# Graph aggregation with layer norm: eight neighbouring rows on a partition instead of two

## The edit

A partition holds eight neighbouring rows of a block of 1,024 instead of two of a block of 256. A half chunk is then one such block, and one DMA loads it (the last half of all stays in four). x, u and out, laid out by the same rule, move in runs of 2,048 bytes instead of 512. The runs of adj in memory stay 2,048 bytes. The words that are turned together (32 columns with the same remainder) lie eight words apart instead of two, and the two transposes of a half split its columns by q instead of by e. TensorE takes its weights by the new order.

```diff
-    E = 2
+    E = 8
...
-    adj_v = adj.rearrange("(g u p e) k -> g u p e k", u=UNITS, p=P, e=E)
+    adj_v = adj.rearrange("(g i p e) k -> g i p e k", i=HALVES, p=P, e=E)
...
-                for v in range(UH):
-                    dst = adj_in[:, (n % RING) * UH + v, :].rearrange("p (e k) -> p e k", e=E)
-                    landed = last_loaded[v] if n == LAST else adj_loaded[n % RING]
-                    sp.dma_start(dst, adj_v[g, i * UH + v, :, :, c * KC:(c + 1) * KC]).then_inc(landed, 16)
+                cols = slice(c * KC, (c + 1) * KC)
+                if n < LAST:
+                    sp.dma_start(adj_in[:, n % RING, :, :], adj_v[g, i, :, :, cols]).then_inc(adj_loaded[n % RING], 16)
+                else:
+                    for v in range(UH):
+                        rows = slice(v * PAIR, (v + 1) * PAIR)
+                        sp.dma_start(adj_in[:, n % RING, rows, :], adj_v[g, i, :, rows, cols]).then_inc(last_loaded[v], 16)
...
-                src = adj_in[:, slot * UH:(slot + 1) * UH, :].rearrange("p u (t k s e) -> p e (u t) k s", t=E, s=B, e=E)
-                dst = adj_t[:, c % 2, :].rearrange("p (k e i n r) -> p i e n k r", e=E, i=HALVES, n=TILES // HALVES, r=B)[:, i]
-                for e in range(E):
-                    last = nc.vector.transpose(dst[:, e], src[:, e])
+                src = adj_in[:, slot, :, :].rearrange("p n (q s e) -> p q n e s", s=B, e=E)
+                dst = adj_t[:, c % 2, :].rearrange("p (q e i n r) -> p i q n e r", e=E, i=HALVES, n=E, r=B)[:, i]
+                for q in range(QC):
+                    last = nc.vector.transpose(dst[:, q], src[:, q])
...
-                    w, q = divmod(j // 2, Q)
+                    q, e = divmod(j, E)
...
-                                                x_rep[part, c * (W // C) + w, q, half * D:(half + 1) * D],
+                                                x_rep[part, c // 2, (c % 2) * QC + q, e * D:(e + 1) * D],
...
-                pool.dma_start(out_v[:, g * UNITS:(g + 1) * UNITS, :],
+                pool.dma_start(out_v[:, g * HALVES:(g + 1) * HALVES, :],
```

More of the change, by code:

```diff
@@ L31, in build @@
     TILES = ROWS // P
-    UNITS = TILES // E
+    HALVES = TILES // E
     KC = 512
     C = N // KC
-    BLOCKS = KC // (B * E)
+    QC = KC // (B * E)
     J = KC // B
@@ L42, in build @@
     WS = W // STEPS
-    HALVES = 2
-    UH = UNITS // HALVES
+    UH = 4
+    PAIR = E // UH
     RING = 3
@@ L48, in build @@
     LAST = G * C * HALVES - 1
-    assert COLS == 512 and E * D == P and WS * E * D == 512 and SPAN == 2 * 512
-    adj_v = adj.rearrange("(g u p e) k -> g u p e k", u=UNITS, p=P, e=E)
+    assert COLS == 512 and E * D == 512 and HALVES == 2 and WS * E * D == 512 and SPAN == 2 * 512
+    adj_v = adj.rearrange("(g i p e) k -> g i p e k", i=HALVES, p=P, e=E)
     x_v = x.rearrange("(w p e) d -> p w (e d)", p=P, e=E)
@@ L68, in sem @@
             return ctx.enter_context(nc.semaphore(name))
-        adj_in = sb("adj_in", [P, RING * UH, E * KC])
+        adj_in = sb("adj_in", [P, RING, E, KC])
         adj_t = sb("adj_t", [P, 2, J * COLS])
@@ L129, in store_last @@
             eng.wait_ge(last_rows[b], TH)
-            w = (G - 1) * UNITS + b * UNITS // 2
-            eng.dma_start(out_v[:, w:w + UNITS // 2, :],
+            w = (G - 1) * HALVES + b
+            eng.dma_start(out_v[:, w:w + 1, :],
                           h[:, b * 512:(b + 1) * 512].rearrange("p (w f) -> p w f", f=E * D)).then_inc(last_stored[b], 16)
@@ L194, in turn_half @@
                 slot = n % RING
-                dve.wait_ge(adj_loaded[slot], (n // RING + 1) * UH * 16)
+                dve.wait_ge(adj_loaded[slot], (n // RING + 1) * 16)
                 if i == 0 and n >= 2 * HALVES:
                     dve.wait_ge(chunk_used, g * C + c - 1)
-                src = adj_in[:, slot * UH:(slot + 1) * UH, :].rearrange("p u (t k s e) -> p e (u t) k s", t=E, s=B, e=E)
-                dst = adj_t[:, c % 2, :].rearrange("p (k e i n r) -> p i e n k r", e=E, i=HALVES, n=TILES // HALVES, r=B)[:, i]
-                for e in range(E):
-                    last = nc.vector.transpose(dst[:, e], src[:, e])
+                src = adj_in[:, slot, :, :].rearrange("p n (q s e) -> p q n e s", s=B, e=E)
+                dst = adj_t[:, c % 2, :].rearrange("p (q e i n r) -> p i q n e r", e=E, i=HALVES, n=E, r=B)[:, i]
+                for q in range(QC):
+                    last = nc.vector.transpose(dst[:, q], src[:, q])
                 last.then_inc(half_turned, 1)
@@ L208, in turn_last_half @@
                     dve.wait_ge(last_loaded[v], 16)
[L209 to L212, removed]
+                    src = adj_in[:, slot, v * PAIR:(v + 1) * PAIR, :].rearrange("p t (q s e) -> p q t e s", s=B, e=E)
+                    dst = adj_t[:, (C - 1) % 2, :].rearrange("p (q e i v t r) -> p i v q t e r", e=E, i=HALVES, v=UH, t=PAIR,
+                                                             r=B)[:, HALVES - 1, v]
+                    for q in range(QC):
+                        last = nc.vector.transpose(dst[:, q], src[:, q])
                 last.then_inc(half_turned, 1)
```

## What the kernel has to compute

```python
keep = (u >= 0.1)
x_drop = x * keep / (1.0 - 0.1)
y = x + adj @ x_drop
out = (y - mean(y, -1)) / sqrt(var(y, -1) + 1e-5)
```

## The kernel as it stood

| | |
|---|---|
| median of 3 runs | 749.22 us (748.31 to 751.08) |
| the profiled execution: time, span | 750.63 us, 748.6 us |
| TensorE matmul busy | 552.2 us (74%) |
| VectorE busy | 603.8 us (81%) |
| DMA engines | mean 369 GB/s over the span |
| chain of waits | DMA 56%, VectorE 27%, SyncE's queue 11%, issue 4%, TensorE 3% |
| mean granted TensorE clock | 0.887 of full speed |

### Profiler output for the unedited kernel

One profiled execution on the slowest core, in us unless ns is written; L12 is line 12 of the kernel. 1 busy time (PEld: TensorE's weight loads), 2 busy tenths in 40 slices (PEclk: granted clock), 3 DMA queues, 4 the chain that ended last, 5 costly groups with the idle time before them and its releaser, 6 DMA issues.

```text
span 748.6 us, 18192 instructions
## 1 busy us (share of the span) xinstructions
PE 552.2 (74%) x8512; PEld 216.1 (29%) x8512; DVE 603.8 (81%) x427; ACT 25.2 (3%) x49; POOL 34.9 (5%) x36
## 2 busy tenths in 40 slices
PE   1269788687887766867888787687779787668784
PEld 0023222232333222322244232222224332223333
DVE  1588987888879987888878988788887997788875
ACT  1011100111000000000010000000000000000000
POOL 4000000000000300000000040000000040000001
PEclk9998989899989899889899988989899888999987
DMA  9999999999999999999999999999999999999951
GB/s 292 361 387 387 387 386 387 382 379 386 386 385 385 379 388 386 386 386 383 387 386 377 383 389 387 386 381 383 386 386 386 383 379 391 387 384 386 387 203 29
DMA packets 143770, 275.91 MB, mean 369 GB/s; under 512 B 8400, under 2 KB 11472, under 8 KB 143696
## 3 DMA queue, kind: packets, MB, share of 16 engines
q1 hardware_dynamic: 139792, 268.73, 97.9%
q0 software_dynamic: 1296, 4.72, 1.9%
q10 hardware_dynamic: 2608, 1.31, 0.6%
HBM read 272.63 MB, written 2.10 MB: 367 GB/s over the span
## 4 chain that ended last, share of the span: by engine, by line
DMA 56%; DVE 27%; SPq 11%; issue 4%; PE 3%; DVEq 0%
DMA adj_in<-adj 56%; DVE adj_t L201 25%; SPq L144 11%; PE acc L315 1%; PE acc L332 1%; DVE stats L226 1%; DVE mean_var L230 0%; DVE h L286 0%; PE spread L341 0%; DVE h L220 0%; DVE sums L117 0%; DVE var_eps L244 0%; DVEq L60 0%; DVEq L197 0%; DVE var_eps L233 0%
## 5 line engine op out<-in xcount | busy, mean ns | idle before, releaser
L201 DVE STREAM_TRANSPOSE adj_t<-adj_in 128x2048 f32<-128x2048 f32 x254 | 571.7, 2290 | 119.0 <-DMA adj_in<-adj 118.9
L315 PE MATMUL acc<-adj_t,x_rep 32*64 32x512 f32 x8064 | 520.5, 668 | 169.8 <-DVE adj_t L201 169.8
L315 PEld LDWEIGHTS acc<-adj_t,x_rep 32*64 32x64 f32 x8064 | 192.9, 149 | 493.2 <-issue 276.5
L375 POOL TENSOR_TENSOR rstd<-var_eps,neg_half 128x16 f32<-128x16 f32 x3 | 8.8, 2931 | 580.6 <-DVE var_eps L233 580.6
L160 ACT ACTIVATE x_rep<-spread 128x512 f32<-128x512 f32 x32 | 16.5, 602 | 157.9 <-PE spread L300 157.9
L300 PE MATMUL spread<-x_rep,sel 32*128 32x512 f32 x64 | 10.1, 702 | 15.5 <-DVE x_rep L188 15.5
L168 ACT ACTIVATE sums<-acc 128x512 f32<-128x512 f32 x12 | 6.2, 602 | 378.4 <-PE acc L315 378.4
L341 PEld LDWEIGHTS spread<-fold,sums 128*128 128x128 f32 x128 | 14.8, 192 | 6.3 <-issue 6.3
L341 PE MATMUL spread<-fold,sums 128*128 128x64 f32 x128 | 15.7, 277 | 1.0 <-DVE sums L117 1.0
L188 DVE SCALAR_TENSOR_TENSOR x_rep<-x_rep,x_sb 128x1024 f32<-128x1024 f32 x4 | 4.8, 1194 | 14.2 <-DMA x_rep<-u 14.2
L414 POOL TENSOR_TENSOR rstd<-var_eps,neg_half 128x8 f32<-128x8 f32 x2 | 3.3, 1650 | 124.7 <-DVE var_eps L244 124.7
(11 more groups left out here) (17 smaller groups left out, 17.7 us busy)
## 6 DMA issues: line engine op xcount, KB each, us to landing
adj_in<-adj SPq DMA_DIRECT2D x512, 512.0 KB, 7.9
x_sb<-x POOLq DMA_DIRECT2D x3, 512.0 KB, 12.2
x_rep<-u POOLq DMA_DIRECT2D x3, 512.0 KB, 13.8
out<-h POOLq DMA_DIRECT2D x3, 512.0 KB, 7.3
x_sb<-x ACTq DMA_DIRECT2D x1, 512.0 KB, 5.2
x_rep<-u ACTq DMA_DIRECT2D x1, 512.0 KB, 13.0
out<-h ACTq DMA_DIRECT2D x1, 256.0 KB, 2.3
out<-h SPq DMA_DIRECT2D x1, 256.0 KB, 2.3
```

The costliest lines, as they stand in the source:

```text
L201: last = nc.vector.transpose(dst[:, e], src[:, e])
L315: last = nc.tensor.matmul(acc[r][half * D:(half + 1) * D, :], x_rep[part, c * (W // C) + w, q, half * D:(half + 1) * D], adj_t[part, c % 2 ...
L375: nc.gpsimd.tensor_tensor(rstd[:, :], var_eps[:, :], neg_half[:, :], ALU.pow).then_inc(rstd_ready, 1)
```

## Forecast, written ahead of the run

It took the loads of adj to bound the kernel before, and VectorE's transposes after: 254 x 4.45 = 1,130 us, plus 10 us for the last eight, about 29 other work and about 21 waiting, gives 1,190 us, range 741 to 1,210.

## On the chip

Change in run time: +36.0%.

| | before | after |
|---|---|---|
| median | 748.76 us (4 runs) | 1018.79 us (4 runs, 1017.28 to 1019.3) |
| profiled execution: time, span | 750.63, 748.6 us | 1017.28, 1015.2 us |
| VectorE busy | 603.8 us (81%) | 990.7 us (98%) |
| TensorE matmul busy | 552.2 us (74%) | 618.3 us (61%) |
| mean granted TensorE clock | 0.887 | 0.796 |

The ratio is 1.3598, 95% interval 1.3561 to 1.3634: the kernel is 270 us slower.

A forecast was written before the change was run, and what follows sets the result against it.

The forecast's parts named there:

- the loads are the limit: Kernel before: loads of adj set the pace; VectorE transposes a half in 4.50 us, then waits about 0.9 us.
- one full step more: VectorE's transposes at 32 bytes: each element needs its own fetch, 2.11 ns an element, 4.45 us a transpose.
- 254 times the mean of one: VectorE's large transposes in the changed kernel: 254 x 4.45 = 1,130 us.
- The eight small transposes: The last eight transposes on VectorE: 10 us.
- VectorE's other work: VectorE's work besides transposes: about 29 us.
- The waits at the start and the end: VectorE waits about 21 us: 14.2 for u at the start and 7.04 for the last products.
- Joining the four load issues of a half into one: Loads of adj: four issues become one, which lies off the path, so no gain was counted.
- longer runs of x, u and out: First two slices, at 292 and 361 GB/s against 387: 2,048-byte runs remove 5.9 us of lost transfer.
- The strongest way to the other side: VectorE's reads: one stream hides its fetches at any stride, loads stay the limit, about 743 us; faster given 0.38.
- Two outcomes with little between them: Whole kernel: either the full surcharge, 1,190 us, or none, about 743 us, with little between.
- half a step: VectorE's transposes: a smaller surcharge per element would give about 910 us.

## Review

### Why the prediction was right, and which of its terms was mis-sized

The prediction said 1,190 us, with slower (0.55) as the likelier side; measured were 1,018.79 us, 36% over the kernel before. The main cause is the one it named. VectorE's transposes read words 32 bytes apart instead of 8, a transpose of 2,048 elements went from 2,290 to 3,864 ns, and VectorE took over from the loads as the limit. Two kernels show it from both sides. The changed kernel with only its reads put back to 8 bytes took 746.05 us, with transposes of 2,290 ns. The old kernel with only its reads set to 32 bytes took 1,020.96 us, with transposes of 3,872 ns.

- **In the kernel before the loads are the limit, and VectorE waits 0.9 us of the 5.40 us in which a half chunk of 2 MB lands: right.** A half now takes VectorE 7.56 us and it hardly waits for loads any more (7.7 us in all, 118.9 before).
- **Each element 32 bytes from the last takes one full step more, 2.11 ns instead of 1.055: the kind was right, the size too large.** It is 1.81 ns (from transposes of 2,048 and 512 elements, 3,864 and 1,080 ns), so 0.72 of a step. A transpose took 3.86 us, not the 4.45 forecast; over 254 of them that is 149 us of the 175 us between the forecast and the profiled span of 1,015.2 us. Nothing in the trace of before had such a read, so the size was open.
- **The transposes' time is 254 times the mean of one: slightly off.** Neighbouring transposes overlap by about 0.1 us in the profile: 254 x 3,864 ns is 981 us, but their busy time is 955.8 us. This is the other 26 us. The eight small transposes took 8.0 us, not 10, and VectorE's other work 26.9 us, not 29. The waits at the start and the end were forecast at 21 us. VectorE waited 8.6 us for u, 3.9 us for the last products and 7.7 us for early halves, and 24.5 us in all: near the forecast, but of another make-up.
- **Joining the four load issues of a half into one does nothing, as they are off the path: not contradicted.** With only the reads put back, loads ran at 385 GB/s from the third to the 38th slice of the span, as in the kernel before, and the gain of all the rest together was 3.5 us (ratio 0.9954, interval 0.9937 to 0.9971). No run had the 2 MB load without the longer runs of x, u and out, so how the 3.5 us divide was not tried.
- **The longer runs of x, u and out (2,048 bytes instead of 512) bring 5.9 us if VectorE keeps up: too much.** With only the reads put back, the second slice of the span ran at 387 GB/s instead of 361, but the first only at 342. What is still missing there is 45/387 of 18.6 us, or 2.2 us, so by this estimate 3.7 of the 5.9 us came back, close to the 3.5 us between the medians. The estimate had taken the whole slow start for a matter of run length.
- **The strongest way to the other side, one read stream hiding its fetches at any distance: refuted.** VectorE alone, with no load and no product beside it, needed 1.79 ns an element at 32 bytes.
- **"Two outcomes with little between them": wrong.** The measured one lies between, at 0.72 of a step, where the prediction had only half a step, at 910 us. That the range of 741 to 1,210 us held it says little: its lower end belongs to the outcome with no surcharge, its upper end to the doubled one, and nearly any surcharge falls between.

The Trainium skill (SBUF — State Buffer, section Door 1: The DMA port swizzle, the note on cachelines) says that a read stream needs at least two hits in a 16-byte line to run at the full rate. The runs agree: 1.03 ns an element at 8 bytes, 1.75 at 16. The same note counts a stride of 4 fp32 words as free; the kernel with reads four words apart took 1,012.66 us, so there the measurement decides.

The Trainium skill (Vector Engine (DVE) Microarchitecture Reference, section 5.2 Measured stream behaviour on trn2) lists 1.73 ns a column for a program with two sources of which one hops 4 KiB at every element; the transposes here, with one source and steps of 16 and 32 bytes, came to 1.75 to 1.81. It also asks for pairs of adjacent words for the full rate, while a single source two words apart ran at 1.03 to 1.055 ns here, so there too the measurement decides.

### What to carry to other kernels

When a layout change widens the distance between the words that VectorE reads in turn, price that read before the transfers it improves: for a transpose in fp32, 8 bytes cost nothing here, and 16 bytes or more cost 1.68 to 1.81 ns an element instead of 1.04. The operation counts: a multiplication of 512 elements paid 0.39 ns an element for eight words instead of two, and a transpose of that size 0.75. Compare the surcharge with the slack in the steady state (here 0.9 us in 5.40), since beyond it each further nanosecond counts in full. A price that no row shows can be had from a kernel of a few instructions at two sizes, without the rest of the computation. The length of one record can include time under the next, so the busy time of the whole group is looked at beside the mean.

### What the hardware showed beyond that

- Transposes whose reads lie three words apart cost 1.31 ns an element. Four reads 12 bytes apart touch three lines of 16 bytes; at the 1.75 ns of one read per line that would be 3 x 1.75 / 4 = 1.31. So the transposes' numbers from 1 to 4 words fit one line in 1.75 ns or one element in 1.04 ns, whichever is longer. This is an inference from the fit. It does not explain the 1.68 ns at 16 words, a little below 4 and 8 words. Nor is 1.75 ns the price of a line for every operation: the multiplication of 512 elements eight words apart took 646 ns, 1.26 ns an element with its fixed part counted in. What sets the two prices is open.
- TensorE waited more, and its mean granted clock was lower. Its idle time before the main products rose from 169.8 to 373.5 us while the mean granted clock went from 0.887 to 0.796 of full speed, which lies between its two levels, and the mean matmul from 668 to 740 ns. This cost next to nothing: TensorE has 1% of the chain of waits after the change, and VectorE 86%.
